# First attention: the scores issued ahead of the turning, the turned weights moved bank by bank, the preparation cut into nine pieces

## What was changed

- A unit's turned weights are moved by parts of at most one bank of 512 columns. Consecutive parts alternate between the two banks of `even`, so a part waits for the copy two parts back. The part above column 512 is copied by DVE, the part below by ACT; for widths up to 512 odd units are copied by DVE and even ones by ACT.
- PE issues the scores of unit u+2 before it turns unit u, and DVE takes the row maximum of unit u+2 before it copies unit u.
- The preparation has nine pieces (the turning of the hidden rows, two projections, six turnings of queries and keys), all in the upper bank of the fourth slot, with copies on ACT and DVE in turn. The outputs of all tiles share the lower bank of that slot, and the weighing is split over two units.
- The squares of the row norms are written to `s_all`. The loop is not touched.

```diff
 
-        def copied(u):
-
-            return (a_PTv, u // GH + 1) if u % GH == GH - 1 else (a_PT, u // GH * (GH - 1) + u % GH + 1)
-
-        AT_H, AT_P, AT_SUM, AT_NORM, AT_HIGH, AT_LOW, AT_Q = 3, 4, 7, 9, 10, 11, (13, 14, 15)
+        HALVES, COPIED = [], []
+        for u in range(GH * TILES):
+            W = (u // GH % BT + 1) * P
+            for o in range(0, W, BANK):
+
+                on_dve = o > 0 or (W <= BANK and u % 2 == 1)
+                HALVES.append((u, o, min(W, o + BANK), on_dve))
+                COPIED.append((a_PTv if on_dve else a_PT, sum(1 for x in HALVES if x[3] == on_dve)))
+
+        def halves(u):
+            return [n for n, x in enumerate(HALVES) if x[0] == u]
+
+        AT_H, AT_P, AT_SUM, AT_NORM, AT_HIGH, AT_LOW, AT_Q = 0, (1, 2), 5, 9, 10, 10, (11, 12, 13, 14, 15, 15)
+        KINDS = ((1, 0), (0, 0), (0, 1), (1, 1), (0, 2), (0, 3))
+        PIECES = len(KINDS)
+        aside = slot[3][:, BANK:2 * BANK]
 
+
+        def turned_part(g, n):
+
+            is_key, h = KINDS[n]
+            c = g * CT % BT
+            return kT4[:, row_of(g), h, c * P:(c + CT) * P] if is_key else qT4[:, g % 2, h, :]
 
         def of_layer(w, l):
...
-                        ins = act.activation(g_scr[:, t, :], x_all[:, BT * r + t, :], ACT.Square, scale=DIM ** -0.5,
+                        ins = act.activation(s_all[:, BT * r + t, :], x_all[:, BT * r + t, :], ACT.Square, scale=DIM ** -0.5,
...
+                    act.activation(g_hT, aside, ACT.Copy, scale=nwc[:, 0:1]).then_inc(a_hT, 1)
+
+                def p_copy(g, n):
+                    act.wait_ge(a_qkv, 2 * g + n + 1)
+                    proj = aside.rearrange("p (t c) -> p t c", t=2)
+                    act.activation(g_p[:, 2 * n:2 * n + 2, :], proj[:, :, 0:GQK * GD], ACT.Copy)
+                    c = g * CT % BT + 2 * n
...
+                def qk_copy(g, n):
+                    act.wait_ge(a_q4T, PIECES * g + n + 1)
+                    act.activation(turned_part(g, n), aside, ACT.Copy).then_inc(a_qT, 1)
...
+                    if u >= 2:
+                        act.wait_ge(a_PTp, halves(u - 2)[-1] + 1)
                     act.wait_ge(a_nmax, u + 1)
                     act.activation(g_P[:, u % 2, 0:W], slot[u % 2][:, 0:W], ACT.Exp, bias=g_nmax[:, u % 2:u % 2 + 1],
                                    accum_out=g_sum[:, T % 2, h:h + 1]).then_inc(a_exp, 1)
 
                 def turned(u):
-                    W = (u // GH % BT + 1) * P
-                    act.wait_ge(a_PTp, u + 1)
-                    if u >= len(g_PT):
-                        act.wait_ge(a_PV, (u - len(g_PT)) // GH + 1)
-                    act.activation(g_PT[u % len(g_PT)][:, 0:W], even[:, 0:W], ACT.Copy).then_inc(a_PT, 1)
+                    for n in halves(u):
+                        _, o, e, on_dve = HALVES[n]
+                        if not on_dve:
+                            act.wait_ge(a_PTp, n + 1)
+                            if u >= len(g_PT):
+                                act.wait_ge(a_PV, (u - len(g_PT)) // GH + 1)
+                            act.activation(g_PT[u % len(g_PT)][:, o:e], even[:, n % 2 * BANK:n % 2 * BANK + e - o], ACT.Copy
+                                           ).then_inc(a_PT, 1)
 
                 def tile_out(T):
...
-                    act.activation(g_rT[:, T % 2, :], odd[:, BANK * (T % 2) + DIM:BANK * (T % 2) + 2 * DIM], ACT.Copy
-                                   ).then_inc(a_oT, 1)
+                    act.activation(g_rT[:, T % 2, :], odd[:, DIM:2 * DIM], ACT.Copy).then_inc(a_oT, 1)
...
+                p_copy(0, 0)
+                p_copy(0, 1)
                 high(0)
-                q_copy(0, 0)
-                q_copy(0, 1)
-                expo(0)
+                for n in range(0, PIECES, 2):
+                    qk_copy(0, n)
+                    if n == 0:
+                        expo(0)
                 for u in range(UNITS):
                     if u + 1 < UNITS:
-                        prepare(u + 1)
                         expo(u + 1)
-                    if u % GH != GH - 1:
-                        turned(u)
+                    turned(u)
+                    prepare(u)
                     if u % GH == 1 and u >= GH:
                         tile_out(u // GH - 1)
                 tile_out(TILES - 1)
...
-                    dve.wait_ge(a_PTp, u + 1)
-                    if u >= len(g_PT):
-                        dve.wait_ge(a_PV, (u - len(g_PT)) // GH + 1)
-                    dve.tensor_copy(g_PT[u % len(g_PT)][:, 0:W], even[:, 0:W]).then_inc(a_PTv, 1)
+                    for n in halves(u):
+                        _, o, e, on_dve = HALVES[n]
+                        if on_dve:
+                            dve.wait_ge(a_PTp, n + 1)
+                            if u >= len(g_PT):
+                                dve.wait_ge(a_PV, (u - len(g_PT)) // GH + 1)
+                            dve.tensor_copy(g_PT[u % len(g_PT)][:, o:e], even[:, n % 2 * BANK:n % 2 * BANK + e - o]
+                                            ).then_inc(a_PTv, 1)
...
-                k_copy(0)
-                row_max(0)
+                for n in range(1, PIECES, 2):
+                    qk_copy(0, n)
+                    if n < 4:
+                        row_max(n // 2)
                 for u in range(UNITS):
-                    if u + 1 < UNITS:
-                        prepare(u + 1)
-                        row_max(u + 1)
-                    if u % GH == GH - 1:
-                        turned(u)
+                    if u + 2 < UNITS:
+                        row_max(u + 2)
+                    turned(u)
                     if u % GH == 0 and u >= GH:
                         inverse(u // GH - 1)
                     if u % GH == 2 and u >= GH:
                         norm(u // GH - 1)
-                    if u % GH == 0 and u >= 2 * GH:
-                        residual(u // GH - 2)
+                    if u % GH == 3 and u >= GH:
+                        residual(u // GH - 1)
+                    prepare(u)
                 inverse(TILES - 1)
-                residual(TILES - 2)
                 norm(TILES - 1)
                 residual(TILES - 1)
...
+                def turn_qk(g, n):
+                    if n == 0:
+                        pe.wait_ge(a_lo, g + 1)
+                    elif n % 2:
+                        pe.wait_ge(a_qT, PIECES // 2 * g + (n + 1) // 2)
+                    else:
+                        pe.wait_ge(a_kT, PIECES // 2 * g + n // 2)
+                    is_key, h = KINDS[n]
+                    src = (k4 if is_key else q4).rearrange("p (t h c) -> p h t c", t=CT, c=P)
+                    for t in range(CT):
+                        mm = pe.transpose(aside[:, t * P:(t + 1) * P], src[:, h, t, :], ident[:, :])
                     mm.then_inc(a_q4T, 1)
 
...
-                        pe.wait_ge(a_qT, 2 * g + 2)
-                        pe.wait_ge(a_kT, g + 1)
-
+                    if u % CU < GH:
+
+                        for q in (a_qT, a_kT):
+                            pe.wait_ge(q, PIECES // 2 * g + {a_qT: (1, 2, 3, 3), a_kT: (1, 1, 2, 3)}[q][h])
                     if u >= 2:
                         pe.wait_ge(a_exp, u - 1)
-                    if g + 1 < CHUNKS:
-                        m = u % CU
-                        if m == AT_H:
-                            pe.wait_ge(a_hT, g + 2)
-                        if m == AT_P:
-                            pe.wait_ge(a_p, g + 2)
-                        for part in range(2):
-                            if m == AT_Q[part]:
-                                pe.wait_ge(a_qT, 2 * g + part + 3)
-                        if m == AT_Q[2]:
-                            pe.wait_ge(a_kT, g + 2)
...
                     pe.wait_ge(a_exp, u + 1)
-                    if u:
-                        pe.wait_ge(*copied(u - 1))
-                    for k in range(u // GH % BT + 1):
-                        mm = pe.transpose(even[:, k * P:(k + 1) * P], g_P[:, u % 2, k * P:(k + 1) * P], ident[:, :])
-                    mm.then_inc(a_PTp, 1)
-
-                def weigh(T):
+                    for n in halves(u):
+                        _, o, e, _ = HALVES[n]
+                        if n >= 2:
+                            pe.wait_ge(*COPIED[n - 2])
+                        for c in range(o, e, P):
+                            at = n % 2 * BANK + c - o
+                            mm = pe.transpose(even[:, at:at + P], g_P[:, u % 2, c:c + P], ident[:, :])
+                        mm.then_inc(a_PTp, 1)
+
+                def weigh(T, part):
                     r, t = T // BT, T % BT
-                    pe.wait_ge(*copied(GH * T + GH - 2))
-                    pe.wait_ge(*copied(GH * T + GH - 1))
-                    if T >= 2:
-
-                        pe.wait_ge(a_s, T - 1)
-                    for k in range(t + 1):
+                    mid = (t + 2) // 2
+                    if part == 0:
```

(135 more changed lines are left out.)

3 lines of the change are left out of this document (1 added, 2 removed).

## What the kernel has to compute

```python
xn = _layernorm(x)
h = _rmsnorm(xn, norm_w)
q, k, v = h @ Wq, h @ Wk, h @ Wv           # 4, 2 and 2 heads of 32
q, k = _l2norm(q), _l2norm(k)              # per head
attn = einsum('bhqd,bhkd->bhqk', q, k) * exp(log_temperature)
attn = softmax(where(causal, attn, -inf))
s = xn + gate * (einsum('bhqk,bhkd->bhqd', attn, v) @ Wo)
g = silu(six_layers(xn))                   # the loop
out = x + s * g
```

## The kernel as it stood

| | before |
|---|---|
| median of 3 runs | 1,867.25 us (1,863.71 to 1,871.95) |
| profiled execution | 1,867.34 us, span 1,865.5 us |
| PE busy | 1,705.1 us, 91% |
| DVE busy | 1,585.5 us, 85% |
| ACT busy | 1,244.1 us, 67% |
| POOL busy | 1,322.4 us, 71% |
| PE busy, 80 to 100 us | 14.49 of 20 us |
| DVE busy, 80 to 100 us | 8.22 of 20 us |
| ACT busy, 80 to 100 us | 11.00 of 20 us |
| granted clock of PE, 60 to 80 us | 0.59 |
| granted clock of PE, 180 to 220 us | 1.00 |

### Its profile

How to read it: one execution, slowest core, us unless ns; L and a number is a source line. 1 busy time by engine, 2 the same in 40 slices (tenths; PEclk the granted TensorE clock), 3 DMA queues, 4 the chain that set the end, 5 groups by cost and what they waited for, 6 DMA issues and landing times. The chain is left out here.

```text
span 1865.5 us, 77485 instructions
## 1 busy us (share of the span) xinstructions
PE 1705.1 (91%) x32320; PEld 1257.1 (67%) x32320; DVE 1585.5 (85%) x2633; ACT 1244.1 (67%) x1900; POOL 1322.4 (71%) x845
## 2 busy tenths in 40 slices
PE   2666678999999999999999999999999999999985
PEld 1555446767777777777777777777777777777764
DVE  3455588989999999999999999999999999999982
ACT  2564546667676777767677776767677676767763
POOL 2111177788787878878787887878788787878860
PEclk9698989999999999999999999999999999999996
DMA  4000012212122221222222121222222122221211
GB/s 130 1 1 1 1 35 68 67 46 71 43 68 71 58 59 49 65 65 58 64 58 59 53 78 49 58 64 52 68 56 70 50 58 66 62 53 37 65 41 47
DMA packets 90279, 101.08 MB, mean 54 GB/s; under 512 B 33394, under 2 KB 48368, under 8 KB 89968
## 3 DMA queue, kind: packets, MB, share of 16 engines
q1 hardware_dynamic: 90224, 100.29, 20.5%
HBM read 20.54 MB, written 1.05 MB: 12 GB/s over the span
## 5 line engine op out<-in xcount | busy, mean ns | idle before, releaser
L928 POOL TENSOR_TENSOR rnorm<-ssm,minus_half 128x16 f32<-128x16 f32 x192 | 601.5, 3140 | 8.1 <-DVE ssm L1220 8.1
L1430 PE MATMUL slot<-wqkv,xsT 128*128 (+1 forms) x1152 | 573.3, 608 | 22.3 <-DVE x L1278 15.9
L921 POOL TENSOR_TENSOR qk<-qk,qk_sin 128x1024 f32<-128x1024 f32 x192 | 453.2, 2361 | 127.0 <-DVE qk_sin L1203 127.0
L1430 PEld LDWEIGHTS slot<-wqkv,xsT 128*128 128x128 f32 x1152 | 194.8, 192 | 139.5 <-issue 103.5
L1229 DVE TENSOR_TENSOR qk<-qk,rnorm 128x1024 f32<-128x1024 f32 x192 | 236.9, 1234 | 35.6 <-POOL qk L921 21.8
L1195 DVE TENSOR_TENSOR qk<-slot,rot_l 128x1024 f32<-128x1024 f32 x192 | 234.0, 1219 | 23.0 <-PE slot L1430 11.3
L1203 DVE TENSOR_TENSOR qk_sin<-slot,rot_l 128x1024 f32<-128x1024 f32 x192 | 233.1, 1214 | 0.0
L1213 DVE TENSOR_REDUCE ss<-squares 128x16 f32<-128x1024 f32 x192 | 227.9, 1187 | 0.0
L1486 PEld LDWEIGHTS slot<-PT,Vw 64*64 64x64 f32 x9216 | 191.3, 136 | 48.8 <-issue 48.8
L1498 PEld LDWEIGHTS slot<-wo,oT 128*128 128x128 f32 x1536 | 188.0, 193 | 46.9 <-issue 39.1
L1081 ACT ACTIVATE PT<-slot 128x1024 f32<-128x1024 f32 x96 | 98.1, 1022 | 175.5 <-PE slot L1466 175.5
(11 more groups left out here) (140 smaller groups left out, 3236.8 us busy)
## 6 DMA issues: line engine op xcount, KB each, us to landing
Vw<-V SPq DMA_DIRECT2D x384, 128.0 KB, 2.3
Vw<-V SPq DMA_DIRECT2D x384, 64.0 KB, 2.0
wqkv<-in_L_ffn_Wqkv SPq DMA_DIRECT2D x30, 256.0 KB
wo<-in_L_ffn_Wo SPq DMA_DIRECT2D x24, 128.0 KB
xs<-x SPq DMA_DIRECT2D x48, 56.0 KB
qk<-in_L_attn_x SPq DMA_DIRECT2D x4, 512.0 KB, 4.3
w<-in_L_ffn_W SPq DMA_DIRECT2D x6, 341.0 KB, 3.0
wqkv<-in_L_ffn_Wqkv SPq DMA_DIRECT2D x1, 1536.0 KB
```

The lines of the kernel that those rows point to most:

```text
L921: pool.tensor_tensor(out=qk[:, b, which, :], in0=qk[:, b, which, :], in1=qk_sin[:, which, :], op=ALU.add).then_inc((uq_done, uk_done)[whic ...
L928: pool.tensor_tensor(out=rnorm[:, b, h], in0=ssm[:, b, h], in1=minus_half[:, h], op=ALU.pow).then_inc((rq_done, rk_done)[which], 1)
L1430: mm = pe.matmul(at[:, BANK * h:BANK * h + BANK], xsT[:, b * P:(b + 1) * P], w, start=True, stop=True)
```

## Measured

Run time went down by 1.4%.

The changed kernel takes 1,843.1 us (four runs, 1,837.6 to 1,846.7) where the kernel before took 1,869.0 in the same comparison: the ratio is 0.9864, interval 0.9834 to 0.9893, a gain of 25 us (20 to 31). The profiled execution took 1,842.1 us.

A forecast was written before the change was run, and what follows sets the result against it. With the PE, DVE and ACT chain loosened, each engine's load remains, DVE's about 2.2 us per full-width unit. Four groups fall from 173 to 130 us, about 4 us is given back: gain about 38, giving 1,829 us, range 1,813 to 1,848.

The forecast's parts named there:

- The last group: Final 16 units of the first attention, which prepare nothing: 36 us falls to 31, with DVE needing about 2.2 us per full-width unit.
- The wide group with preparation: 16 first-attention units of full widths that also prepare: 50 us falls to 38 once preparation uses its own bank.
- the second narrow group: Second 16 units of narrow tiles in the first attention: 43 us falls to 30.
- The first narrow group: First 16 units of narrow tiles in the first attention: 44 us falls to 31.
- 4 us given back by the serial start and the tail: First attention: nine serial starting pieces, each waiting for the one bank, and the tail lose about 4 us of the gain.
- Nearly all of it on the path, since the loop starts only after this stage: First attention to loop: nearly all of the gain of about 38 us was to shorten the kernel.
- The strongest way to end slower: Preparation pieces and the shared tile-output bank stall all 16 tiles 3 us beyond the saving: about 1,878 us; slower: chance 0.03.

## Review

### Why the prediction came near, and what it missed

**What the change brought.** The prediction gave 1,829 us, range 1,813 to 1,848, and a gain of 38 us; measured were 1,843 us and a gain of 25 us. Direction and range held. The change gained in the first attention alone, which ended at 195.8 us instead of 229.3, and it gained by letting the chain of PE, DVE and ACT overlap: PE's idle time before the turnings fell from 41.3 to 1.3 us, and ACT's before the exponentials from 63.9 to 10.1 us. No single part of the change carries this. With the preparation in nine pieces kept, but the scores behind the turning, each turning waiting for the copy of the unit before, and the copies divided as before, the attention ended at 217.0 us, 12.3 us ahead of the kernel before. With only PE's scores issued ahead of the turning, in the old kernel and for 11 units of 16, it gained 0.7 us against an old kernel whose PE stream was lengthened to nearly the same number of instructions. Undone singly in the changed kernel, the order of scores and turning cost 8.8 us (11.5 counting a second, redundant wait of PE for the exponential, which this edit dropped too). The division of the copies cost 2.8 and the double buffering 2.2, no more than the 2.7 us by which dropping that wait alone moved the attention's end. Undone together, the three cost 18.5 us (21.2 with the wait), more than the single costs add up to. Why they reinforce one another was not taken apart further.

The prediction sized the attention in four groups of 16 units: narrow and wide tiles of the first sequence, then narrow (128 to 512 keys) and wide (640 to 1,024 keys) tiles of the second. Each but the last also prepares queries, keys and values for the next.

**The last group, forecast 36 to 31 us: right.** Measured from first to last exponential it went from 34.9 to 30.0 us. The prediction took DVE as what would remain, at about 2.2 us for a unit; DVE is busy for 27.1 of 31 us, but PE for 29.1, so PE is the fullest.

**The wide group with preparation, 50 to 38 us, and the second narrow group, 43 to 30: near.** They took 37.7 and 31.8 us. The prediction read the preparation's price as the difference between two groups of equal widths with and without it, and let it fall by half. So it did: 15.3 us before (50.2 less 34.9), 7.7 us after (37.7 less 30.0).

**The first narrow group, 44 to 31 us: wrong.** It took 40.9 us. It was sized like the second narrow group, which took 31.8 with the same widths, and this term alone missed by 10 us. Tile by tile, from one tile's first exponential to the next one's, it took 13.1, 8.1, 8.9 and 10.8 us, the second narrow group 10.4, 4.7, 7.1 and 9.6. In the first tile three of the first preparation's pieces still stand between the units. In the second ACT squares the eight tiles of the second sequence for their norms, from 56.2 to 58.6 us, with the exponentials behind it. PE's granted clock was 1.00 through the first tile and up to 60 us, and 0.60 from 60 to 80 us, near the lower level of 1.2 GHz; so at least the first tile's 2.7 us are not the clock's. With 33 idle instructions added the clock was 0.86 from 60 to 80 us, and the group took 41.5 us, no less. That points to the one-time work; no run took it out.

**4 us given back by the serial start and the tail: not seen as such.** The first exponential came at 42.7 us instead of 44.2, since it no longer waits for all of the preparation, but the pieces behind it are part of the first tile's 13.1 us. From the last exponential to the loop's first gather it took 12.6 us instead of 13.4. So this term erred the other way by 6 us and hid part of the first group's miss: that the attention's 33.5 us came so near the forecast of 38 is partly luck.

**"Nearly all of it on the path, since the loop starts only after this stage": wrong by 7.5 us.** The loop starts after it, but it doesn't run the same. Its first six steps took 175.5 instead of 167.8 us, with PE idle for 11.9 instead of 6.4 us where no wait explains it. PE's busy time there grew too, from 147.1 to 149.4 us; why stays open. The cause of the idle time is the place of the loop's code in PE's instruction stream, which the new code ahead of it had moved. Time from the loop's first to its last gather, over all eleven traces, by the number of instructions in PE's stream:

| PE instructions | kernels | loop, us |
|---|---|---|
| 10,673 and 10,674 | changed: without the redundant wait; with the scores behind the turning; with the three parts undone | 1,504.7; 1,506.7; 1,505.9 |
| 10,690 | before | 1,509.0 |
| 10,732 to 10,736 | before with the scores ahead; changed; changed with the copies as before; before with 45 added; changed with one buffer for the turning | 1,514.5; 1,516.5; 1,514.0; 1,516.4; 1,519.6 |
| 10,768 | changed with 33 added | 1,513.1 |
| 10,929 | changed with 194 added | 1,507.8 |

The old kernel with 45 idle instructions added shows the loss without any of the change, and the changed kernel with 194 added is rid of it; 10,929 is 10,673 and 256. Dropping a redundant wait, which moves the stream to 10,673, made the changed kernel 1,831.9 us, near the 1,829 forecast.

That the stalls are fetches of instructions can be read from the traces. From the loop's first gather to the end, the eleven traces have 102 unexplained idle times of PE of more than 0.25 us, and every one ended 2.1 to 3.4 us after a transfer of 16,384 bytes had begun on the instruction queue, though such stretches fill only a sixth of the loop's first six steps. All eleven have 21 or 22 such transfers over the loop's first six steps and at most one from there to the last gather, while PE repeats one piece of code; between the seventh and the last gather PE has no unexplained idle of over 0.1 us. So the number of fetches hardly differs, and what differs is where in the code they fall: over half of the stalled time (67 of 117 us) stood before or within the dense run of small score multiplications (128 in about 1.5 us), and many transfers passed without a stall. The Trainium skill, "Runtime: NRT & Kernel Launch", section "Instruction fetch mechanics", says that an engine's instructions are refilled in blocks of 16 KiB, 256 instructions; the size of the transfers, their number (41 in the changed kernel's span, for 10,735 instructions) and the return of the fast loop 256 instructions further on agree. The same section calls the cost of crossing a block mostly hidden, and here it isn't: the measurement decides. That return rests on one run, so the period itself is less well shown than the fetches.

The clock does not explain the loss: over the first six steps the granted clock was 0.94 in the kernel before and in the changed one alike. With the 194 instructions added it was 0.97, so part of what that kernel gained there (163.7 us against 175.5) may come by way of the clock.

The strongest way to end slower, stalls of 3 us at every tile from the pieces and the shared bank, did not come. PE waited for a copy or product of the preparation for 15.7 us in all, 1 us a tile.

### What to carry to other kernels

Price a part of a pipelined stage by two stretches of equal work with and without it, and forecast each stretch separately, the first one above all, since it holds the one-time work. Parts that break one cyclic chain don't add up: undo each, but also run each alone before one is called the cause, and compare with a kernel that differs in nothing else, not even in a redundant wait. When a stage shrinks and the total follows only in part, compare the unchanged code's own length in both traces; where it differs by idle time of PE that no wait explains, look for a transfer on the instruction queue that began just before each stall ended, and shift PE's stream by some idle instructions, or drop redundant waits, before looking for a cause in the data flow.

### What the runs showed of the hardware

- With the place of its code in PE's stream the same loop took between 1,504.7 and 1,519.6 us; nothing but 45 instructions added at its start made the old kernel slower by 0.39% (0.18 to 0.60%).
- A PE stall on an instruction fetch ended 2.1 to 3.4 us after the transfer of 16,384 bytes began (102 stalls over eleven traces), and cost 0.25 to 2.4 us. Code that PE repeated 43 times was fetched once: 22 transfers over the first six steps of the changed kernel's loop, none over the following 1,341 us.
- In the compiled programs two waits on one semaphore were packed into one instruction, so 68 added waits made 33 instructions; a redundant wait before a matrix multiplication that had its own made one more for each of 62 units.
- 194 such instructions at the start were not free: they put the first exponential off by 4.1 us.
